# The last block of two mixtures of experts as fp32 down products with the tokens on partitions, router logits in the same layout, and two more constant products at the start

**Trace summary.** The page is one execution under the profiler, slowest core; times in us unless marked ns, Lnnn a source line. Parts: engine busy times, 40 slices in busy tenths (PEclk is TensorE's granted clock), DMA queues, the critical chain, the costliest instruction groups (busy, mean ns, idle before and its releaser), DMA issues. The chain is left out here.

```text
span 217.5 us, 4336 instructions; the slowest of 8 cores (215.2 to 217.5 us)
## 1 busy us (share of the span) xinstructions
PE 197.6 (91%) x1614; PEld 125.2 (58%) x1614; DVE 148.1 (68%) x383; ACT 118.1 (54%) x218; POOL 80.1 (37%) x83
## 2 busy tenths in 40 slices
PE   8798999899989898999879999988787999999992
PEld 2465667464646366887335666642452768888851
DVE  2468774757459679878445677486655698878871
ACT  2266888275554274674544777637742755454631
POOL 4397779312402249020079755528802000000000
PEclk9799999999999999999999999999999999999998
DMA  6629965400000000000000240000000000000001
GB/s 131 220 81 213 294 185 157 138 0 3 0 0 2 2 3 0 0 0 0 0 3 0 75 139 11 3 0 0 3 3 0 3 2 0 0 0 0 3 2 48
DMA packets 5301, 9.37 MB, mean 43 GB/s; under 512 B 1184, under 2 KB 2592, under 8 KB 5280
## 3 DMA queue, kind: packets, MB, share of 16 engines
q1 hardware_dynamic: 4992, 9.05, 14.9%
q10 hardware_dynamic: 288, 0.05, 0.1%
HBM read 8.83 MB, written 0.26 MB: 42 GB/s over the span
## 5 line engine op out<-in xcount | busy, mean ns | idle before, releaser
L135 PE MATMUL bank<-busy 128*128 128x512 bf16 x140 | 37.8, 400 | 1.0 <-POOL busy L1559 1.0
L1056 ACT ACTIVATE work_a<-bank 128x512 f32<-128x512 f32 (+1 forms) x29 | 17.1, 597 | 23.4 <-PE bank L987 23.4
L1505 POOL TENSOR_TENSOR moe_l<-raw,moe_h 128x768 fp32r<-128x768 f32 (+1 forms) x15 | 26.3, 1762 | 8.9 <-ACT moe_h L1500 8.8
L211 POOL TENSOR_TENSOR rstd<-ve,power 128x2 f32<-128x2 f32 x16 | 11.2, 709 | 47.1 <-DVE ve L189 47.1
L559 DVE TENSOR_REDUCE mneg<-bank 128x8 bf16<-128x1024 f32 x16 | 19.6, 1224 | 8.4 <-PE bank L397 6.2
L1097 DVE TENSOR_TENSOR work_b<-ffn_h,work_b 128x512 fp32r<-128x512 f32 (+2 forms) x32 | 22.9, 716 | 2.2 <-ACT work_b L1050 2.1
L135 PEld LDWEIGHTS bank<-busy 128*128 128x128 bf16 x140 | 13.5, 103 | 15.5 <-issue 4.9
L1050 ACT ACTIVATE work_b<-ffn_h 128x512 fp32r<-128x512 f32 (+2 forms) x32 | 20.0, 626 | 4.3 <-DVE ffn_h L1122 3.6
L1108 DVE TENSOR_TENSOR work_a<-work_a,bank 128x512 f32<-128x512 f32 x24 | 16.5, 687 | 7.6 <-PE bank L991 7.4
L419 PE MATMUL bank<-spread,K 64*128 64x256 f32 x128 | 21.1, 408 | 0.0
L329 POOL TENSOR_TENSOR spread<-Q,masks 128x512 f32<-128x512 f32 (+1 forms) x16 | 18.4, 1179 | 4.0 <-DVE spread L329 3.1
(11 more groups left out here) (195 smaller groups left out, 399.2 us busy)
## 6 DMA issues: line engine op xcount, KB each, us to landing
raw<-in_moe_g SPq DMA_DIRECT2D x4, 384.0 KB, 3.9
raw<-in_moe_u SPq DMA_DIRECT2D x4, 384.0 KB, 4.1
raw<-in_moe_d SPq DMA_DIRECT2D x4, 384.0 KB, 3.1
xattn_W<-in_xattn_W SPq DMA_DIRECT2D x2, 320.0 KB, 6.5
rows<-in_rows SPq DMA_DIRECT2D x1, 640.0 KB, 7.3
la_w<-in_la_w SPq DMA_DIRECT2D x1, 533.0 KB, 3.8
ctxT<-in_ctxT SPq DMA_DIRECT2D x2, 256.0 KB, 6.6
raw<-in_moe_g SPq DMA_DIRECT2D x1, 320.0 KB, 7.1
```

What stands on the lines that cost most here:

```text
L135: pe.matmul(bank, self.busy[:, :], cols(self.busy[:, :], 1, 4), start=True, stop=True)
L1056: act.activation(b["sg"][0:r, f % 2, :], c.bank01[0:r, f % 2, :], ACT.Silu, bias=0.0 if k["bg"] is None else k["bg"]).then_inc(self.sg_rea ...
L1505: pool.tensor_tensor(lo, w, f32(hi), ALU.subtract).then_inc(lo_done, 1)
```

**Old kernel.**

- time, median of 3 runs: 220.44 us (219.59 to 220.86)
- profiled execution, its own time: 219.33 us
- its span on the slowest core: 217.5 us (215.2 to 217.5 over the cores)
- granted TensorE clock, mean by core: 0.989 to 1.0
- busy: TensorE, VectorE, ScalarE, GpSimd: 91%, 68%, 54%, 37% of the span
- constant products on TensorE: 140, 37.8 us
- chain of waits that ended last, TensorE's share: 24% of the span

**Task.**

```python
def _L0_ffn_ref(layer_input, gate_w, w_gate_up, w_down, shared_w_gate, shared_w_up, shared_w_down, shared_gate_w):
    x = layer_input.reshape(-1, D)
    shared = silu(x @ shared_w_gate.T) * (x @ shared_w_up.T) @ shared_w_down.T      # 352 columns
    shared = shared * sigmoid(x @ shared_gate_w.T)
    probs = softmax(x @ gate_w.T)                                                    # 16 experts
    rw, sel = top_k(probs, 2);  rw = rw / rw.sum()
    combine = zeros.at[arange, sel].set(rw)
    g, h = split(einsum('nd,edf->nef', x, w_gate_up))                                # 64 columns each
    return einsum('nef,efd,ne->nd', silu(g) * h, w_down, combine) + shared

def _L1_ffn_ref(x, Wg, Ws1, Ws3, Ws2, We1, We3, We2):
    vals, idx = top_k(sigmoid(x @ Wg), 2);  vals = vals / vals.sum()                 # 8 experts
    w = zeros.at[arange, idx].add(vals)
    shared = silu(x @ Ws1) * (x @ Ws3) @ Ws2                                         # 256 columns
    h = silu(einsum('td,edf->tef', x, We1)) * einsum('td,edf->tef', x, We3)
    return (shared + einsum('tef,efd,te->td', h, We2, w)) / 3

x = x + _L0_xattn(layernorm(x), ctx);  x = x + _L0_attn(layernorm(x));  x = x + _L0_ffn_ref(layernorm(x))
x = x + _L1_xattn(layernorm(x), ctx);  x = x + _L1_attn(layernorm(x));  x = x + _L1_ffn_ref(layernorm(x))
```

**Patch.** In both mixtures the last block's h is not split. Its down product is made in fp32 from the raw weights, one product for each of the four token tiles, with h as the stationary operand, into two PSUM banks with tokens on partitions; the sum of all other blocks is copied by ScalarE as before and added into the same banks by a product with the identity, in place of the transposes. The last block of the first mixture gets a copy of its raw weights (`last_down`, by GpSimd). The factor 1/3 of the second mixture moves from ScalarE's copy to VectorE's sum. The constant products ahead of the last two down products go from three and three to two. Where the last block has expert weights of its own, their product comes before the down product of the block two behind. The router's logits are made tile by tile with tokens on partitions, in twelve products of 18 columns, without copy and transposes. The constant products at the beginning go from 12 to 14. In the gated network of the linear attention the order of the work is unchanged.

```diff
--- before
+++ after
...
@@ -831,14 +830,17 @@
         pool.memset(self.C[:, :, :], 0.0).then_inc(self.prepared, 1)
 
 
-    def tensor_logits(self, pe, ident):
-        (gh, gl), out = self.gates, self.core.bank67[0:18, 0, :]
-        pe.matmul(out, gh, self.X.Xh[:, :], start=True, stop=False)
-        pe.matmul(out, gl, self.X.Xh[:, :], start=False, stop=False)
-        pe.matmul(out, gh, self.X.Xl[:, :], start=False, stop=True).then_inc(self.lt_done, 1)
-        pe.wait_ge(self.lt_ready, 1)
+    def tensor_logits(self, pe):
+
+        (gh, gl), X = self.gates, self.X
         for t in range(T):
-            op = pe.transpose(self.core.bank67[:, 1, 18 * t:18 * t + 18], self.LT[:, P * t:P * t + P], ident[0:18, 0:18])
+            if t % 2 == 0:
+                pe.wait_ge(X.ready, X.count(t // 2))
+            at = slice(P * t, P * t + P)
+            for tokens, gates in ((X.Xh, gh), (X.Xh, gl), (X.Xl, gh)):
+                first = t == 0 and gates is gh and tokens is X.Xh
+                op = pe.matmul(self.core.bank67[:, 0, 18 * t:18 * t + 18], tokens[:, at], gates, start=first,
+                               stop=tokens is X.Xl, skip_group_check=True)
         op.then_inc(self.logits_done, 1)
 
     def tensor_turn(self, pe, ident):
...
@@ -849,8 +851,6 @@
 
     def scalar(self, act):
         E, EX = self.E, self.EX
-        act.wait_ge(self.lt_done, 1)
-        act.activation(self.LT[:, :], self.core.bank67[0:18, 0, :], ACT.Copy).then_inc(self.lt_ready, 1)
         if self.shared_gate:
             act.wait_ge(self.L_ready, 1)
             act.activation(self.e1[:, :, E:EX], self.L[:, :, E:EX], ACT.Exp, scale=-1.0).then_inc(self.act_step, 1)
...
@@ -878,7 +878,7 @@
 
         dve.wait_ge(self.logits_done, 1)
         dve.wait_ge(self.prepared, 3)
-        logits = self.core.bank67[:, 1, 0:18 * T].rearrange("p (t e) -> p t e", t=T)
+        logits = self.core.bank67[:, 0, 0:18 * T].rearrange("p (t e) -> p t e", t=T)
         dve.tensor_copy(self.L[:, :, :], logits[:, :, 0:EX]).then_inc(self.L_ready, 1)
         if self.shared_gate:
             chain(dve.tensor_copy(self.vals[:, :, 0:E], logits[:, :, 0:E]))
...
@@ -1000,12 +1003,18 @@
 
         def down(f):
             k, r = self.blocks[f], self.blocks[f]["rows"]
-            pe.wait_ge(self.h_lo, f0 + f + 1)
+            pe.wait_ge(self.h_lo, self.d0 + f + 1)
             out = c.bank67[:, 0, :] if f < self.apart else c.bank45[:, 1, :]
             pe.matmul(out, k["dh"], b["Hh"][0:r, f % 2, :], start=f in (0, self.apart), stop=False)
             pe.matmul(out, k["dl"], b["Hh"][0:r, f % 2, :], start=False, stop=False)
-            pe.matmul(out, k["dh"], b["Hl"][0:r, f % 2, :], start=False, stop=f in (self.apart - 1, self.F - 1))\
+            pe.matmul(out, k["dh"], b["Hl"][0:r, f % 2, :], start=False, stop=f in (self.apart - 1, self.halved - 1))\
               .then_inc(self.down_done, 1)
+
+        def natural(t):
+
+            pe.wait_ge(self.h_ready, f0 + self.F)
+            return pe.matmul(self.natural_tile(t), b["h"][:, (self.F - 1) % 2, P * t:P * t + P],
+                             self.blocks[-1]["d"], start=t % 2 == 0, stop=False, skip_group_check=True)
 
         bank_free(pe)
         for h in range(2):
...
@@ -1017,9 +1026,12 @@
                 for m in self.makers:
                     if m < 2:
                         weights(m)
-            if f >= 2:
+            last = f == self.F - 1
+            if last and f in self.makers:
+                weights(f)
+            if 2 <= f < self.halved + 2:
                 down(f - 2)
-                if f in self.makers:
+                if f in self.makers and not last:
                     weights(f)
             if self.apart and f == self.apart + 3:
                 pe.wait_ge(self.apart_ready, 1)
...
@@ -1027,17 +1039,37 @@
                     op = pe.transpose(self.apart_natural(t), b["y"][:, P * t:P * t + P], ident[:, :])
                 op.then_inc(self.apart_turned, 1)
         pe.wait_ge(self.sg_ready, f0 + self.F - 1)
-        for f, fillers in zip((self.F - 2, self.F - 1), self.fillers):
-            c.keep_busy(pe, c.bank01[:, self.F % 2, :], fillers)
-            down(f)
-        if self.apart:
-            pe.wait_ge(self.apart_scaled, T)
+        pe.wait_ge(self.hm_ready, f0 + self.F - 1)
+        if not self.natural:
+            c.keep_busy(pe, c.bank01[:, self.F % 2, :], self.fillers)
+            down(self.F - 2)
+            down(self.F - 1)
+            for h in range(2):
+                pe.wait_ge(self.y_ready, 2 * self.n + h + 1)
+                for t in (2 * h, 2 * h + 1):
+                    op = pe.transpose(self.natural_tile(t), b["y"][:, P * t:P * t + P], ident[:, :])
+                op.then_inc(self.turned, 1)
+            return
+        c.keep_busy(pe, self.natural_bank(0), self.fillers)
+        down(self.halved - 1)
+        self.natural_ready(pe)
         for h in range(2):
+            for t in (2 * h, 2 * h + 1):
+                natural(t)
             pe.wait_ge(self.y_ready, 2 * self.n + h + 1)
-            for i in range(2):
-                at = HALF * h + P * i
-                op = pe.transpose(c.bank67[:, h, P * i:P * i + P], b["y"][:, at:at + P], ident[:, :])
+            for t in (2 * h, 2 * h + 1):
+                op = pe.matmul(self.natural_tile(t), b["y"][:, P * t:P * t + P], ident[:, :], start=False, stop=True,
+                               skip_group_check=True)
             op.then_inc(self.turned, 1)
+
+    def natural_bank(self, h):
+
+        if not self.natural:
+            return self.core.bank67[:, h, :]
+        return (self.core.bank01, self.core.bank23)[h][:, self.F % 2, :]
+
+    def natural_tile(self, t):
+        return self.natural_bank(t // 2)[:, P * (t % 2):P * (t % 2) + P]
 
     def scalar(self, act, meanwhile={}):
 
...
@@ -1046,7 +1078,7 @@
         def high(f):
             r = self.blocks[f]["rows"]
             act.wait_ge(self.h_ready, f0 + f + 1)
-            after(act, self.down_done, f0 + f - 1)
+            after(act, self.down_done, self.d0 + f - 1)
             act.activation(b["Hh"][0:r, f % 2, :], b["h"][0:r, f % 2, :], ACT.Copy).then_inc(self.h_hi, 1)
 
         for f in range(self.F):
...
@@ -1070,14 +1102,15 @@
                                    scale=self.router.shared_weight(t)).then_inc(self.apart_scaled, 1)
             if f in meanwhile:
                 meanwhile[f]()
-        high(self.F - 1)
+        if not self.natural:
+            high(self.F - 1)
         if self.apart:
             act.wait_ge(self.apart_added, 1)
-        act.wait_ge(self.down_done, f0 + self.F)
+        act.wait_ge(self.down_done, self.d0 + self.halved)
         for h in range(2):
             at = slice(HALF * h, HALF * h + HALF)
             if self.out_bias is None:
-                op = act.activation(b["y"][:, at], c.bank45[:, 1, at], ACT.Copy, scale=self.out_scale)
+                op = act.activation(b["y"][:, at], c.bank45[:, 1, at], ACT.Copy)
             else:
                 op = act.activation(b["y"][:, at], c.bank45[:, 1, at], ACT.Identity, bias=self.out_bias)
             op.then_inc(self.y_ready, 1)
...
@@ -1121,10 +1154,11 @@
                 dve.wait_ge(self.w_done, self.made[f])
                 dve.tensor_tensor(b["h"][0:r, i, :], b["hm"][0:r, i, :], c.bank45[0:r, 0, :], ALU.mult)\
                    .then_inc(self.h_ready, 1)
-        low(self.F - 1)
-
-    def natural(self, h):
-        return self.core.bank67[:, h, 0:HALF].rearrange("p (t d) -> p t d", d=D)
+        if not self.natural:
+            low(self.F - 1)
+
+    def natural_half(self, h):
+        return self.natural_bank(h)[:, 0:HALF].rearrange("p (t d) -> p t d", d=D)
 
 
 class SelfAttention:
...
@@ -1469,11 +1503,18 @@
         routers = [Router(core, 0, L0_E, (gates_h[:, 0, :], gates_l[:, 0, :]), combT, halves[1], True),
                    Router(core, 1, L1_E, (gates_h[:, 1, :], gates_l[:, 1, :]), combT, halves[2], False)]
         f1, f2 = len(la_blocks), len(la_blocks) + n0
-        ffns = [GatedFFN(core, 0, 0, 0, la_blocks, halves[0], out_bias=la_bd, fillers=(1, 0)),
-                GatedFFN(core, 1, f1, 0, m0_blocks[M0_BLOCKS:] + m0_blocks[0:M0_BLOCKS], halves[1], combT, routers[0],
+
+        last_down, last_down_ready = sb("last_down", [P, P]), sem("last_down_ready")
+        last_part = len(parts) - 1
+        m0_blocks[M0_BLOCKS - 1]["d"] = last_down[:, :]
+        m1_blocks = moe_blocks(M1_ROWS, m1_spreads)
+        m1_blocks[-1]["d"] = raw[last_part % RING][:, n1 - 1 - parts[last_part][2], :]
+        ffns = [GatedFFN(core, 0, 0, 0, 0, la_blocks, halves[0], natural=0, out_bias=la_bd, fillers=1),
+                GatedFFN(core, 1, f1, f1, 0, m0_blocks[M0_BLOCKS:] + m0_blocks[0:M0_BLOCKS], halves[1], combT,
+                         routers[0], natural_ready=lambda pe: pe.wait_ge(last_down_ready, 1),
                          apart=n0 - M0_BLOCKS, apart_to=x)]
```

(50 more changed lines are left out.)

**Forecast.** Where the change acts, a serial chain between engines was taken as the bound, not TensorE's throughput. Gains of 3.4 + 1.1 = 4.5 us, less 0.3 for waits, gave 216.2 us, range 214.6 to 218.4.

**Outcome.** Run time went down by 3.1%.

| | before | after |
|---|---|---|
| time, median of 4 runs each | 220.65 us (219.59 to 221.21) | 213.49 us (213.42 to 214.20) |
| span of the profiled execution, slowest core | 217.5 us | 211.8 us |
| spans over the cores | 215.2 to 217.5 us | 210.1 to 211.8 us |
| constant products on TensorE | 140, 37.8 us | 134, 35.8 us |

The ratio is 0.9688, with a 95% interval of 0.9645 to 0.9731: 6.9 us faster, 5.9 to 7.8. In all that follows medians count every execution, while ratios, and the gains in us that go with them, leave out the few slow executions, in nearly all of which cores of one die show a lower granted clock.

A forecast was written before the change was run, and what follows sets the result against it.

The forecast's parts named there:

- The ends of the mixtures: End of both mixtures: taking the last h's split and down products off the chain between engines saves 1.7 us twice, 3.4 us.
- The logits: Router logits in both mixtures: twelve small products without copy and transposes save 0.55 us each, 1.1 us together.
- The beginning: Start of the kernel: the two constant products end before the first transposes and count for at most 0.2 us.
- The deduction for new waits: Off the summed gain of 4.5 us: 0.3 us for waits that come forward in place of those removed.
- The way to the other side: Routers and mixtures: fewer constant products and short router products let the clock fall, giving 222 us; chance of slower 0.05.

**Why the time fell by 6.9 us, where 4.2 us were forecast.**

**The ends of the mixtures were the main cause, and right.** The forecast took the split of the last h and its down products off the chain between the engines and counted 1.7 us for each of two mixtures. Measured from the last h on, the first lost 6.03 - 4.26 = 1.77 us and the second 7.85 - 6.22 = 1.63 us, 3.4 us together, about half of the 6.9 us. With the new down products alone the kernel took 216.16 us against 220.43 (4.8 us by the ratio, with an interval of 2.7 to 6.9), and its stages moved by 1.78 and 1.69 us. One reading on the way was too simple: a new fp32 product of 128 x 128 is two instructions in the trace, 0.22 us, twice a transpose, so VectorE's last sum ends only 1.23 us sooner. It costs little because the end is set by the first half: four stores are issued one after another from the first sum on, for 1.8 us. That the size came out to 0.1 us is in part luck: the higher price of the products was not foreseen, nor that half of them stand behind the first sum.

**The logits were under-sized.** Forecast were 0.55 us in each mixture, from twelve products of 0.10 us in place of three products, a copy and four transposes. With this part alone the way from the normalisation to the first read of the logits became 0.87 us shorter in the first mixture and 0.67 us in the second, 1.5 us instead of 1.1. The price of the products was near (0.11 us), but from the first of them to that read it is 1.62 us where it was 1.98: the way itself is 0.36 us shorter and not 0.55. The remaining 0.51 and 0.31 us were missing from the forecast: each pair of tiles now waits for its own half of the tokens, so the first products run before the last low part is made, where all of them stood behind it. The forecast also took the copy and its waits for half of the old way; TensorE's idle time there was 0.68 of 1.96 us, but the sum made no use of that.

**The beginning was the step that failed.** The forecast gave the two added constant products at most 0.2 us, because they end before the first transposes, and left them out of its sum. With them alone the kernel took 218.72 us against 220.43, 1.1 us less by the ratio (0.3 to 1.9). The whole change without them took 215.52 us, within the forecast range of 214.6 to 218.4; with them it took 213.49, below it. They act on TensorE's idle gap ahead of the transposes. In the kernel before, core 0 stood idle for 1.39 us there, its granted clock was then 0.50 from 8 us to a little after 11 us, and it reached the first attention scores at 13.13 us. With 14 products alone, and tokens that came at the same time, the gap was 1.16 us, the clock stayed at 1.00 and the scores came at 11.41 us. In the profile of the kernel before the other cores kept their clock there, but the time is that of the slowest core, and in most executions some core was late: 25 of 200 cores lay over 1.2 us above the median of their run with 12 products, in 19 of 25 executions, and none of 80 with 14. The twelve products, begun at 1.00 us on every core, end between 5.08 and 6.30 us on the 40 cores of the five profiled kernels with twelve. The Trainium skill (TensorE: Matmul & The Clock Gate, section "What's actually happening") says that the throttled state is the default, which activity releases, and that the number of products that run at the low clock differs between runs of one kernel. The traces agree, and here it differs between the cores of one run as well. The forecast had read the clock as a mean, 0.989 on that core, and not asked where the missing hundredth lies.

**The deduction for new waits had no ground.** 0.3 us were taken off for waits that come forward. None did: 0.2 us lost at the turn of the combine weights came back in the same mixture. Instead 0.33 us came from a side effect: a copy by GpSimd that the change adds, put alone into the kernel before, lets GpSimd's part of the normalisation ahead of the first mixture start that much sooner, on all cores.

**The way to the other side did not come.** A clock that falls over the short router products was named as the strongest risk, at 222 us. The twelve products with full stationary operands, with VectorE's wait for the last, took 1.6 us instead of the 2.4 us feared, and the cores' mean clock in the profile after the change is 0.999 to 1.0. Each weight load has a row of 0.19 us, but the loads overlap and start 0.11 us apart. The Trainium skill (TensorE: Matmul & The Clock Gate, section "LDWEIGHTS (loading the stationary operand)") puts a weight load at its columns over 1.2, in ns, which for 128 columns gives an estimate of 0.107 us. The measured distance of 0.11 us agrees with it, the loads' own rows of 0.19 us do not.

The sum of what was measured: 1.77 + 1.63 at the ends, 0.87 + 0.67 for the logits, 0.33 for GpSimd, 1.1 at the beginning, 6.4 us, within the interval of the measured 6.9 us (5.9 to 7.8). The 1.1 us are those of the kernel before; in the changed kernel the same two products took the median from 215.52 to 213.49 us. Open is why GpSimd begins sooner, and which cores fall: in the five profiled kernels with 12 products 9 of the 14 cores with gaps of 1.39 us and more ran at half clock afterwards, none of the 26 with shorter ones. On the five that did not fall the products had ended early, at 5.10 to 5.21 us, and the gaps were 1.46 to 1.82 us; on seven of the nine that fell they had ended at 5.38 to 5.63 us, and the other two had the longest gaps, 1.86 and 2.23 us. Whether the gap or the early end decides, no run tells.

**What to carry to other kernels.**

Where the time is that of the slowest core, look for what happens to one core in some executions, and price a filler by the clock of the stretch behind it, not by whether it fits the idle time. When a last step can be made in the layout that its reader wants, everything between the engines on that way falls off, which can pay even if the products cost more. At the end of a kernel the first store's start can count for more than the last result, as long as the stores are issued one after another.

**What was not expected of the hardware.**

- After a gap of 1.39 us between two stretches of work one core's granted clock went from 1.00 to 0.50 (2.4 to 1.2 GHz) from 8 us to a little after 11 us; it reached its first scores 1.7 us later than the same core did after a gap of 1.16 us. Five other cores with gaps of 1.46 to 1.82 us kept 1.00.
- Ten constant products (4.45 us) were too few for three cores to reach the pace of the full clock: the next three products took 1.49 us instead of 0.81, while the column of the granted clock read 1.00.
- GpSimd began an operation 0.32 us sooner after its operand was ready (0.34 instead of 0.66 us) when one more instruction ran some 34 us earlier on it, on all eight cores. The cause stays open.
